# Output projection, routing and dispatch in one stage pipelined by batch, with unsplit float32 products and sums of rows in line

### What is the reference?

```python
y = attention(layernorm(x)) @ W_out + b_out            # sublayer 1
x = x + layernorm(y)
xf = layernorm(x)                                      # sublayer 2
s = sigmoid(xf @ Wr.T + br)
# the 4 best of 8 groups of experts, in them the 6 best experts
w = 2.5 * s[chosen] / s[chosen].sum()
moe = sum(g[:, None] * (square(relu(xf @ w1.T)) @ w2.T) for w1, w2, g in experts)
shared = square(relu(xf @ Ws1.T)) @ Ws2.T
x = x + layernorm(shared + moe)
```

### What does the change do?

- The output projection joins the dispatch in one stage (`output_and_dispatch`): two batches are projected and routed ahead, then in the loop over batches every engine interleaves batch b's choice, scatter and shared expert with the projection, norms and router product of batch b + 2.
- Output, router, shared and expert products are single float32 products; the splits into high and low parts are gone, and the experts' weights lie on chip once instead of twice.
- The weights' loads wait for the batches; four of the sixteen clears of `h_slots` move from the blocks' stage into the dispatch.
- The shared result stays on chip in `z`; `y_rows` holds six rows a token. Four row buffers instead of two feed the scatter.
- Blocks: one float32 copy of the weights, no parts, and VectorE scales both halves of a block's rows in one instruction.
- `combine_rows` sums by additions in place (three rows, then pairs on VectorE, the shared row on GpSimd), tile by tile with six buffers; the stage boundary ahead of it is gone.

```diff
                 for b in range(B):
-                    sp.wait_ge(z_ready, 2 * b + 2)
-                    dst = y_rows[0:T * Y0, :].rearrange("(t k) d -> t k d", k=Y0)[b * S:(b + 1) * S, K0, :].rearrange("(q p) d -> p q d", p=P)
-                    sp.dma_start(dst, z[:, :, :]).then_inc(stored, 16)
+                    sp.wait_ge(h_turned, b + 1)
+                    for g in range(2 * b, 2 * b + 2):
+                        chunk = slice(CHUNK * g, CHUNK * (g + 1))
+                        sp.dma_start(weights0[:, chunk, :], a["b_w"][chunk].rearrange("e p n -> p e n")).then_inc(w_in, 16)
+                    n = ROWS // FILLS
+                    sp.dma_start(h_slots[b * n:(b + 1) * n, :].rearrange("(p i) d -> p i d", p=P), zero[:, :, :].to_broadcast([P, n // P, D])
+                                 ).then_inc(filled, 16)
                 sp.wait_ge(pads_ready, 1)
...
+                def project(b):
+                    pe.wait_ge(oT_ready, KT * b + KT)
+                    if b:
+                        pe.wait_ge(y_ready, 2 * b)
+                    for q in range(NQ):
+                        for k in range(KT):
+                            mm = nc.tensor.matmul(py[q // 2][:, (q % 2) * D:(q % 2 + 1) * D], oT[:, k, q * P:(q + 1) * P],
+                                                  w_out[:, k, :], start=(k == 0), stop=(k == KT - 1))
+                        if q % 2:
+                            mm.then_inc(y_done, 1)
...
+                def shared(b):
+                    for i in range(2):
+                        u = 2 * b + i
+                        if u:
+                            pe.wait_ge(act_ready, u)
+                        for k in range(KT):
+                            mm = nc.tensor.matmul(ph[:, :], shared_w[:, i, k * M0:(k + 1) * M0], hT[b % 2][:, k, :],
+                                                  start=(k == 0), stop=(k == KT - 1))
+                        mm.then_inc(up_done, 1)
+                        pe.wait_ge(act_ready, u + 1)
+                        if b and i == 0:
+                            pe.wait_ge(z_ready, 2 * b)
+                        for q in range(NQ):
+                            mm = nc.tensor.matmul(pz[q // 2][:, (q % 2) * D:(q % 2 + 1) * D], act[:, q * P:(q + 1) * P],
+                                                  shared_w[:, i, WC0:], start=(i == 0 and q % 2 == 0), stop=(i == 1 and q % 2 == 1))
+                        mm.then_inc(down_done, 1)
...
+                pe.wait_ge(out_in, 32)
+                turn_o(0)
...
+                project(1)
+                pe.wait_ge(router_in, 32)
+                turn_h(0)
+                router(0)
+                turn_h(1)
+                router(1)
+                pe.wait_ge(shared_in, 16)
+                for b in range(B):
+                    if b == B - 1:
+                        pe.wait_ge(pos_ready, b)
+                        pe.wait_ge(run_ready, B)
+                        nc.tensor.matmul(count, ones[:, :], run[:, B - 1, :], start=True, stop=True).then_inc(counted, 1)
+                    ranks(b)
+                    if b + 2 < B:
+                        turn_o(b + 2)
+                        project(b + 2)
+                    shared(b)
+                    if b + 2 < B:
+                        turn_h(b + 2)
+                        router(b + 2)
...
                 for b in range(B):
-                    shared(b)
-                    keep_z(b)
-                    if b + 1 < B:
-                        normalise(b + 1)
-                        keep_hT(b + 1)
-                    fill(b, 2)
-                    if b + 1 < B:
-                        exponential(b + 1)
-                    split_weights(2 * b + 1)
-                    fill(b, 3)
-                    if b + 1 < B:
-                        split_weights(2 * b + 2)
-                        fill(b + 1, 0)
-                        fill(b + 1, 1)
+                    for q in range(NQ):
+                        fill(b, q)
+                        if q == 0 and b + 2 < B:
+                            keep_oT(b + 2)
+                        if q == 1:
+                            shared(b)
+                            if b + 1 < B:
+                                exponential(b + 1)
+                            if b + 2 < B:
+                                normalise_y(b + 2)
+                        if q == 2 and b + 2 < B:
+                            normalise_x(b + 2)
+                            keep_hT(b + 2)
...
+                def take_x(b):
+                    v.wait_ge(t_ready, NQ * b + NQ)
+                    nv.tensor_tensor(c.x[:, four(b), :], c.x[:, four(b), :], t[:, :, :], ALU.add).then_inc(x_ready, 1)
+                    v.wait_ge(x_ready, b + 1)
...
+                v.wait_ge(router_in, 32)
                 for b in range(B):
+                    scores(b)
+                    if b + 1 < B:
+                        take_x(b + 1)
+                    choices(b)
                     place(b)
...
-                for b in range(B):
-                    ranks(b)
-                    if b == B - 1:
-                        pe.wait_ge(run_ready, B)
-                        nc.tensor.matmul(count, ones[:, :], run[:, B - 1, :], start=True, stop=True).then_inc(counted, 1)
-                    down(b)
-                    if b + 1 < B:
-                        turn(b + 1)
-                        router(b + 1)
-                        up(b + 1)
-
-
-def relu2_blocks(c, name, weights0, h_rows, y_rows, h_slots, block_expert, block_start):
+                        take_y(b + 2)
+                    squares(b)
...
-                    k_ = 0
                     for k in range(KT):
-                        for x, y in PRODUCTS:
-                            mm = nc.tensor.matmul(ph[i % 2][:, 0:SLOTS], wb[i % 3][:, x, k * M0:(k + 1) * M0], hT[i % 2][y][:, k, :],
-                                                  start=(k_ == 0), stop=(k_ == 3 * KT - 1))
-                            k_ += 1
+                        mm = nc.tensor.matmul(ph[i % 2][:, 0:SLOTS], wb[i % 3][:, k * M0:(k + 1) * M0], hT[i % 2][:, k, :],
+                                              start=(k == 0), stop=(k == KT - 1))
                     mm.then_inc(up_done, 1)
...
                     for q in range(NI):
-                        for k_, (x, y) in enumerate(PRODUCTS):
-                            mm = nc.tensor.matmul(py[i % 2][q][:, 0:D], ap[i % 2][x][:, q * P:(q + 1) * P],
-                                                  wb[i % 3][:, y, WC0:], start=(k_ == 0), stop=(k_ == 2))
+                        mm = nc.tensor.matmul(py[i % 2][:, q * D:(q + 1) * D], act[i % 2][:, q * P:(q + 1) * P],
+                                              wb[i % 3][:, WC0:], start=True, stop=True)
                     mm.then_inc(down_done, 1)
...
-                    nc.scalar.copy(wb[i % 3][:, :, :], weights0[:, bass.ds(expert, 1), :, :].rearrange("p a b n -> p (a b) n")).then_inc(w_ready, 1)
+                    nc.scalar.copy(wb[i % 3][:, :], weights0[:, bass.ds(expert, 1), :].rearrange("p a n -> p (a n)")).then_inc(w_ready, 1)
...
-                    nv.tensor_scalar(ys[i % 3][:, 1, :], py[i % 2][1][:, 0:D], hs[i][:, 1, D:D + 1], None, ALU.mult).then_inc(y_second, 1)
-
-                def round_of(m, fresh, final):
+                    nv.tensor_tensor(ys[i % 3][:, :, :], py[i % 2][:, :].rearrange("p (q d) -> p q d", d=D),
+                                     hs[i][:, :, D:D + 1].to_broadcast([P, NI, D]), ALU.mult).then_inc(y_ready, 1)
...
-                for b in range(B):
-                    if b > 1:
-                        sp.wait_ge(y_ready, NQ * (b - 1))
-                    for q in range(NQ):
-                        lo = (b * S + q * P) * Y0
-                        sp.dma_start(got[b % 2][:, q, :, :], y_rows[lo:lo + P * Y0, :].rearrange("(p k) d -> p k d", k=Y0)).then_inc(rows_in[b], 16)
+                for t_ in range(NT):
+                    if t_ >= NG:
+                        sp.wait_ge(y_ready, t_ - NG + 1)
+                    lo = t_ * P * K0
+                    sp.dma_start(got[t_ % NG][:, :, :], y_rows[lo:lo + P * K0, :].rearrange("(p k) d -> p k d", k=K0)).then_inc(rows_in[t_ % NG], 16)
...
+                def halve(n):
+                    v.wait_ge(rows_in[n % NG], 16 * (n // NG + 1))
+                    nv.tensor_tensor(got[n % NG][:, 0:3, :], got[n % NG][:, 0:3, :], got[n % NG][:, 3:6, :], ALU.add).then_inc(halves, 1)
+
+                halve(0)
                 for b in range(B):
-                    v.wait_ge(rows_in[b], 16 * NQ)
-                    if b > 1:
-                        v.wait_ge(t_ready, NQ * (b - 1))
-                    for q in range(NQ):
-                        nv.tensor_reduce(y[b % 2][:, q, :], got[b % 2][:, q, :, :].rearrange("p k d -> p d k"), AX.X, ALU.add).then_inc(y_ready, 1)
-                    for q in range(NQ):
-                        v.wait_ge(y_ready, NQ * b + q + 1)
```

(189 more changed lines are left out.)

346 lines of the change are left out of this document (147 added, 199 removed).

### What does the profiler show before the change?

How to read it: one execution, slowest core, us unless ns; L and a number is a source line. 1 busy time by engine, 2 the same in 40 slices (tenths; PEclk the granted TensorE clock), 3 DMA queues, 4 the chain that set the end, 5 groups by cost and what they waited for, 6 DMA issues and landing times. The chain is left out here.

```text
span 2393.2 us, 39986 instructions
## 1 busy us (share of the span) xinstructions
PE 1785.6 (75%) x11582; PEld 1368.0 (57%) x11582; DVE 1561.9 (65%) x3280; ACT 1189.9 (50%) x2662; POOL 872.1 (36%) x961
## 2 busy tenths in 40 slices
PE   5799845405887126899758869999998939999980
PEld 2455434305666004333446647777778929999980
DVE  5566365734666576888388657777775438888855
ACT  1266423415998111588310027777774427777740
POOL 2134216643676241000135557777770320000005
PEclk9699765557999658799879989999998959999995
DMA  4333042256777425122034342322217345555523
GB/s 141 116 82 85 9 162 95 91 206 215 236 240 223 191 85 185 52 70 56 5 114 125 103 132 93 110 95 102 107 74 256 108 166 193 207 218 219 219 81 98
DMA packets 157503, 320.83 MB, mean 134 GB/s; under 512 B 23039, under 2 KB 86023, under 8 KB 151760
## 3 DMA queue, kind: packets, MB, share of 16 engines
q1 hardware_dynamic: 138176, 276.63, 34.1%
q0 software_dynamic: 15264, 34.00, 4.1%
q10 hardware_dynamic: 3968, 9.05, 1.2%
HBM read 202.78 MB, written 132.52 MB: 140 GB/s over the span
## 5 line engine op out<-in xcount | busy, mean ns | idle before, releaser
L566 POOL TENSOR_SCALAR d_att_probs<-d_att_probs,d_att_rinv 128x128 f32<-128x128 f32 (+3 forms) x256 | 276.4, 1085 | 118.4 <-DVE d_att_rinv L577 118.0
L1739 POOL DMA_INDIRECT y_rows<-b_moe_y,b_moe_dest x158 | 156.1, 988 | 116.1 <-DVE b_moe_y L1709 68.2
L464 PE MATMUL wide<-d_att_k,d_att_q 128*128 128x128 f32 (+3 forms) x512 | 184.2, 443 | 17.4 <-DMA d_att_k<-k_dram 17.4
L517 ACT ACTIVATE d_att_probs<-wide,d_att_nmax 128x128 f32<-128x128 f32 (+3 forms) x256 | 136.3, 533 | 115.1 <-DVE d_att_nmax L572 115.1
L2433 PE MATMUL wide<-e_moe_hT_high,e_moe_w_high 128*128 128x256 f32 x644 | 183.4, 285 | 13.3 <-DVE e_moe_w_low L2503 13.3
L2433 PE MATMUL wide<-e_moe_hT_high,e_moe_w_low 128*128 128x256 f32 x644 | 183.2, 285 | 0.0
L2433 PE MATMUL wide<-e_moe_hT_low,e_moe_w_high 128*128 128x256 f32 x644 | 183.2, 285 | 0.0
L2566 POOL DMA_INDIRECT e_out_got<-y_slots,e_pos x32 | 32.0, 1000 | 394.8 <-PEq L2560 385.6
L919 DVE TENSOR_REDUCE c_att_rmax<-wide 128x2 f32<-128x1024 f32 x128 | 152.6, 1220 | 22.5 <-PE wide L696 21.9
L2503 DVE TENSOR_TENSOR e_moe_w_low<-e_moe_w,e_moe_w_high 128x768 fp32r<-128x768 f32 x161 | 151.3, 954 | 21.2 <-ACT e_moe_w_high L2463 18.7
L835 ACT ACTIVATE c_att_probs<-bank 128x512 f32<-128x512 f32 x256 | 135.1, 597 | 43.3 <-PE bank L737 43.1
(11 more groups left out here) (435 smaller groups left out, 5824.7 us busy)
## 6 DMA issues: line engine op xcount, KB each, us to landing
e_moe_w<-in_e_w SPq DMA_DIRECT2D x23, 2688.0 KB, 9.6
b_moe_h<-h_rows SPq DMA_DIRECT2D x79, 264.0 KB, 2.8
h_slots<-b_moe_zero SPq DMA_DIRECT2D x16, 1280.0 KB, 6.4
q_dram<-d_in_rot SPq DMA_DIRECT2D x64, 256.0 KB, 3.5
d_att_q<-q_dram SPq DMA_DIRECT2D x16, 1024.0 KB, 5.0
o_dram<-d_att_o SPq DMA_DIRECT2D x64, 256.0 KB, 2.0
d_out_oT<-o_dram SPq DMA_DIRECT2D x32, 512.0 KB, 5.3
b_out_got<-y_rows SPq DMA_DIRECT2D x16, 896.0 KB, 8.0
```

Of the source, the lines that this page charges most:

```text
L464: nc.tensor.matmul(stile[qt], qs[s][:, u, qt * P:(qt + 1) * P], ks[s][:, 0, 0:w], start=True, stop=False)
L517: nc.scalar.activation(probs[j % 2][:, qt, 0:width[qt]], stile[qt], ACT.Exp, bias=nmax[:, j, qt:qt + 1], accum_out=rsum[:, j, qt:qt + 1]). ...
L566: g.tensor_scalar(tile, tile, rinv[:, j, qt:qt + 1], None, ALU.mult).then_inc(scaled, 1)
L1739: g.indirect_dma_start(y_rows[:, :], bass.IndirectOffsetOnAxis(ap=dest[i % 3][:, q:q + 1], axis=0), ys[i % 3][:, q, :], None, bounds_check ...
```

### What were the times without the change?

| | before |
|---|---|
| time, median of 3 runs | 2389.09 us (2386.8 to 2394.61) |
| profiled execution: time, span | 2394.9 us, 2393.2 us |
| PE, DVE, ACT, POOL busy in the span | 1785.6, 1561.9, 1189.9, 872.1 us |
| mean granted TensorE clock | 0.855 |

### What did the forecast say?

Scatters were to bind the dispatch, GpSimd's sends the blocks and loading the sums; savings of 56, 34 and 19 us, together 109, less 6 for new waits, gave 2286 us, range 2252 to 2325.

### What happened to the run time?

Change in run time: -3.2%.

The kernel takes 2312.08 us (median of 4 runs, 2304.79 to 2322.54) where it took 2387.95 us (median of 4): a ratio of 0.9683, with a 95% interval of 0.9638 to 0.9728. That is some 76 us less, inside the range of 2252 to 2325 us and 26 us above the forecast of 2286 us.

The account below looks back on a forecast made before the run.

Parts of the forecast that it names:

- 6 taken back for new waits: Whole kernel: 6 us deducted from the 109 us of savings for waits that the new order adds.
- Dispatch: Projection and routing: output projection under other batches' routing, first slots at 329 us, 36 us a batch; 56 us saved.
- Dispatch, the scatters: Dispatch: 96 scatters at 1102 ns plus about 0.3 us between bind, 135 us; done near 475, padding near 492.
- Blocks: Blocks' stage: ScalarE relieved, GpSimd's sends bind at 202 us, about 216 with filling and draining; 34 us saved.
- Sums: Sums of rows: with adds in line, bound by loading six rows of seven, about 60 us; 19 us saved.
- The rival of the clock: Blocks: at TensorE's lower clock 79 blocks take about 370 us, 120 more; kernel 2434 us; chance of slower 0.04.

### Why the total fell inside the range, and which steps behind it were wrong

**The main cause.** The kernel became some 76 us shorter, ratio 0.9683 (0.9638 to 0.9728), where 103 were forecast. In the profiled executions 49.6 us came from projection and dispatch (272.4 to 222.8 us), 20.6 from the sums of rows (76.3 to 55.7) and 11.1 from the blocks (253.0 to 241.9), while the attention ahead of them, which was not changed, took 8.1 us more. Forecast were 56, 19 and 34 us, and 6 taken back for new waits. In the dispatch the order counts most: with the projection and router product only one batch ahead the slots of two batches (the rows that their tokens are scattered to, which every scatter waits for) were ready 47.1 us apart instead of 35.8, and the stage took 249.1 us at the same work of the engines, so that 26.3 of the 49.6 us hang on the second batch ahead. The single products alone, put into the kernel before, took projection and dispatch from 272.4 to 264.7 us. The two were not tried together without the rest, so the sizes need not add up.

**Dispatch: right in distance and direction, one reason of it wrong.** Forecast were slots 36 us apart and 56 us saved; measured were 35.8 us and 49.6. Of these, 22.8 us lie ahead of the first slots, 15.0 between the first and the last, and 11.8 behind the last. But the prediction put the gain down to the projection running under the routing of other batches. With all four batches projected first, in the same stage, the slots came 27.5 us apart instead of 35.8 and the stage took 215.4 us instead of 222.8. The first slots were later and the chain of every batch shorter; hiding the projection is not what paid, it cost 7 us of the stage. What did pay besides the order lies at the end of the stage: from the last slots to the first block 73.1 us passed before and 61.3 after, and 74.5 in the kernel with only the products changed, which still split the experts' weights and stored the shared result. That these two are what made up the 12 us is read from the traces, not tried.

**Dispatch, the scatters.** The forecast had GpSimd's scatters bind, 135 us of them, and the padding behind them done 216 us after the start of the stage (492 less 276). Its sum does not close: from first slots at 329 us, 135 us end at 464 and not at the 475 that it went on with, and it gives no reason for these 11 us. The blocks began after 222.8 us. The first slots came as forecast, 54 us after the start, but the scatters took 154 us (338.9 to 492.9 us, start to start), because GpSimd's program takes the roots of the norms of batch b + 2 between the scatters of batch b. Its timeline in the kernel after:

```profile
364.43 1.04 POOL L1368 TENSOR_TENSOR b_in_root<-b_in_x_ve,mhalf 128x4 f32<-128x4 f32 x1 [8.78 <-DVE b_in_x_negated L1433]
...
405.05 1.04 POOL L1368 TENSOR_TENSOR b_in_root<-b_in_x_ve,mhalf 128x4 f32<-128x4 f32 x1 [6.30 <-DVE b_in_x_negated L1433]
...
478.96 0.96 POOL L1378 DMA_INDIRECT h_rows<-b_in_rows,b_in_slot  x1 [5.19 <-ACT b_in_rows L1317]
```

Twice the scatters stand, for 8.78 and 6.30 us, until VectorE has the statistics of a batch that was only just projected; before, the same two waits were 2.65 and 3.92 us. A third wait, of 5.19 us, is for rows that ScalarE fills. With the projection of all batches ahead, the scatters ran from 353.3 to 482.3 us, 129 us, with no root among them. So most of what the scatters took beyond the forecast came from interleaving the projection, and the 11 us left without a reason hid part of it.

**Blocks: the step that failed.** The forecast was that ScalarE, busy for 205.03 of 250 us, gives way to GpSimd's sends as the limit, that the sends run without a stop, and that this saves 34 us and leaves 216. ScalarE's work did fall, to 123 us, but 11.1 us were saved, and not by that step: a round of six blocks took 17.17 us before and 17.18 after, means of eleven rounds. The step took every transfer to be in time: the clears of `h_slots`, writes of 1280 KB of zeros, one in each round, were not in the sum. After each of the twelve the sends stopped for 0.8 to 2.6 us, in eleven cases 1.5 or more, while TensorE waited for a block's load and VectorE for a send to land, so that the sends took 222.9 us from the first to the last. With the twelve clears moved into the dispatch the stops went and the sends took 202.6 us, the blocks took 221.7 us, 31.3 less than before, the dispatch stayed at its length, and the kernel took 2294.11 us, ratio 0.9576 (0.9560 to 0.9592). So the 202 us of sends, which the prediction worked out, were right; they became the limit only there, with 19 us for filling and draining where 14 were allowed. Which of the two waits binds, the load's or the landing's, was not separated, as in the round that was looked at both ended within 0.3 us of each other, nor was the share of the slow products that follow a stop.

The Trainium skill, on its page "DMA: Bandwidth & Descriptors", section "Issuing engines are not separate DMA queues", says that transfers of the sync engine and of GpSimd run on the same 16 DMA engines and interleave there. The trace agrees: the clear was issued by the sync engine, and behind it a send that GpSimd had issued landed late as well, VectorE waiting for it for 3.34 us.

The 11.1 us that were saved came ahead of those rounds. From the first load of a block to the first clear in the loop 35.4 us passed before and 23.7 after. The kernel before had issued four more clears there, ahead of the second round's loads; TensorE waited 7.47 us for a load, and the sends stopped for 7.23 us. The change moved these four into the dispatch, and the prediction gave that move no price. That the gain came from it is read from the traces; no run moved these four alone.

**Sums: the size right, the reason not.** About 60 us were forecast, bound by loading six rows of seven. The stretch took 55.7 us, but not by loading. The windows of the sums in the kernel after (PE, PEld, DVE, ACT, POOL, clock, DMA share, GB/s):

```profile
760.00:770.00 10.00, 0.00 (x0) 0.00 (x0) 9.80 (x22) 0.91 (x2) 4.88 (x7) 0.50 1.02 416
770.00:780.00 10.00, 0.00 (x0) 0.00 (x0) 9.83 (x22) 1.17 (x3) 6.50 (x8) 0.50 0.94 299
780.00:790.00 10.00, 0.00 (x0) 0.00 (x0) 9.80 (x22) 2.08 (x4) 8.21 (x10) 0.50 0.43 149
```

The loads run at up to 416 GB/s and are nearly over at 790 us; VectorE is busy for 9.8 of every 10 us from 760 to 790. It is still the limit, with 43.23 us of work instead of 57.13. That is 13.9 of the 20.6 us saved. Another 6.5 lie at the start: VectorE's first sum began 11.0 us after the first load before, when it waited for four tiles, and 4.5 us after it now, when it waits for one (812.57 less 801.6, and 753.5 less 749.0). That the forecast of 19 us came so near is luck, as its reason did not hold.

**The rival of the clock.** The way to a slower kernel was a fall of TensorE's clock in the blocks, which would have made float32 products the limit. The granted clock of the stretch fell only from 0.93 to 0.89, and by the timeline the slow products stand behind the stops (four records of products 1.91 us, and 1.03 us when the engine had run on). In one round of the kernel after the granted clock was 1.00 from 590 to 591 us, just behind a wait of 1.93 us, 0.50, its lower level, from 592 to 594, and 0.84 from 594 to 596; with the clears gone it was 1.00 in the middle of the blocks, against 0.91. The Trainium skill, page "TensorE: Matmul & The Clock Gate", section "HAM oscillation — how this bites in real kernels", tells of a kernel whose products start cold again behind each wait for a transfer; the trace agrees in the 1.91 us behind the stop, though the first microsecond behind it was still at the full clock.

**What was not in the sum.** The attention ahead of the change ended 8.1 us later in the profiled execution after than before (284.3 against 276.2 us), although its code is the same. In the kernel with only the dispatch's products changed, where the projection too is untouched, it ended at 283.7 us, and in the one with one batch ahead at 277.8. It moves by that much from one execution or build to another; what moves it stays open.

### What carries over to other kernels?

When the busiest engine of a stage is relieved, look at what else recurs with the same period before pricing the next engine, and compare the length of a round before and after: here a round stayed at 17.2 us although ScalarE lost two fifths of its work, as a bulk write in every round became a wait of its own. The same writes cost nothing in a stage where the DMA engines had room. In a chain that passes over several engines per batch, having the next batches' inputs ready counted for more (26.3 us) than the length of single products (some 8 us); work put into the chain itself lengthened every turn, so what doesn't fit its gaps may be better done ahead. A term may have the right size for the wrong reason: check which engine is full in the result, not only the length.

### What did the runs show of the hardware?

A write of 1280 KB from the sync engine held up both the loads behind it and GpSimd's sends: the sends stopped for 1.71 us in one round, and with these writes moved away 158 sends ran 1.29 us apart to the end. With all the clears in the dispatch, 260 GB/s were moved there instead of 153 between 300 and 447 us, and the stage was no longer (222.9 against 222.8 us).
